# Last stage: the final section leaves the loop, and 24 of the 25 chunks are turned and stored beside it

## The edit

The loop of TensorE and of VectorE ends one section earlier, and the last section is written out behind it with `final=True`; the loop bounds less one and less two (`early`, `prior`) come from two more counters that VectorE computes in the sort stage and that both engines load at the head of the last stage. In the written-out section TensorE turns chunks 0 to 18 between the matmuls of its second and its third group; chunks 19 to 23 follow the section's product, and chunk 24, in a bank of its own, waits for the section's result to be added. VectorE finishes chunks 0 to 15 ahead of that addition, and 16 to 23 and then 24 behind it. The store is now three transfers: chunks 0 to 15, 16 to 23, and 24. GpSimd and ScalarE run as before.

```diff
@@ -607,6 +607,8 @@
             link(nc.vector.tensor_scalar(scount[:, 2:3], scount[:, 0:1], 0.5, 0.25, ALU.mult, ALU.add))
             link(nc.vector.tensor_scalar(scount[:, 2:3], scount[:, 2:3], MAGIC, -MAGIC, ALU.add, ALU.add))
             link(nc.vector.tensor_tensor(scount[:, 3:4], scount[:, 0:1], scount[:, 2:3], ALU.subtract))
+            link(nc.vector.tensor_scalar(scount[:, 4:5], scount[:, 0:1], -1.0, None, ALU.add))
+            link(nc.vector.tensor_scalar(scount[:, 5:6], scount[:, 0:1], -2.0, None, ALU.add))
             link(nc.vector.tensor_copy(sect_count[:, :], scount[:, :]))
             dve.wait_ge(sec_turned, 1)
             link(nc.vector.tensor_copy(basecol[:, :], bank[1][0:LO, 0:2]))
@@ -704,7 +706,7 @@
         return ctx.enter_context(nc.sbuf_tensor(name, shape, dt))
 
     k.sect = sb("sect", [1, 2, MAXSEC], I32)
-    k.sect_count = sb("sect_count", [1, 4], I32)
+    k.sect_count = sb("sect_count", [1, 6], I32)
     k.ident = sb("ident", [P, P])
     return k
 
@@ -1895,11 +1897,13 @@
                 load_slots(s)
             sp.wait_ge(slot_in, sections * 16)
             sp.nop(nofuse=True)
-            sp.wait_ge(result_set, 2)
-            sp.dma_start(out_dram[0:(NC - 1) * CN, :].rearrange("(c p) f -> p c f", p=CN), res[:, 0:NC - 1, :])\
-              .then_inc(result_out, 16)
+            for n, (c0, c1) in enumerate(((0, 16), (16, NC - 1))):
+                sp.wait_ge(result_set, 2 * n + 2)
+                sp.dma_start(out_dram[c0 * CN:c1 * CN, :].rearrange("(c p) f -> p c f", p=CN), res[:, c0:c1, :])\
+                  .then_inc(result_out, 16)
+            sp.wait_ge(result_set, 5)
             sp.dma_start(out_dram[(NC - 1) * CN:N, :], res[0:LAST, NC - 1, :]).then_inc(result_out, 16)
-            sp.wait_ge(result_out, 32)
+            sp.wait_ge(result_out, 48)
 
         @block.gpsimd
         def _(pool):
@@ -1968,12 +1972,20 @@
                 nc.tensor.matmul(bank[5][:, 0:BPC * DIM], ohT[:, :], bds[:, :, :].rearrange("n b w -> n (b w)"),
                                  start=True, stop=True).then_inc(shift_done, 1)
 
-            def section(s, first):
+            early = pe.value_load(k.sect_count[0:1, 4:5], min_val=NC - 1, max_val=MAXSEC - 3)
+            prior = pe.value_load(k.sect_count[0:1, 5:6], min_val=NC - 2, max_val=MAXSEC - 4)
+
+            def turn_out(c):
+
+                tile, at = (bank[5], 0) if c == NC - 1 else (bank[6 + c // 16], c % 16 * FEAT)
+                return nc.tensor.matmul(tile[0:CN, at:at + FEAT], acc[:, c, :], k.stack4[:, :], start=True, stop=True)
+
+            def section(s, first, final=False):
                 for g in range(NGR):
                     pe.wait_ge(mixed_set, s * NGR + (g + 1))
                     for b in range(g * GB, (g + 1) * GB):
                         if b >= 3 or not first:
-                            pe.wait_ge(sum_set, s * BPC + (b - 2))
+                            pe.wait_ge(sum_set, prior * BPC + (BPC + b - 2) if final else s * BPC + (b - 2))
                         nc.tensor.matmul(bank[b % 3][0:K, 0:NB * FEAT], t.bas[g][:, b - g * GB, :],
                                          t.mixed[g][:, b - g * GB, :, :].rearrange("p j f -> p (j f)"),
                                          start=True, stop=True).then_inc(sum_done, 1)
@@ -1981,6 +1993,13 @@
                         turn(s + 1)
                     if g == 1:
                         shift(s + 1)
+                    if g == 1 and final:
+                        pe.wait_ge(result_set, 1)
+                        for c in range(16):
+                            last = turn_out(c)
+                        last.then_inc(turned, 1)
+                        for c in range(16, 19):
+                            turn_out(c)
                 pe.wait_ge(sum_set, s * BPC + BPC)
                 if not first:
                     pe.wait_ge(acc_set, s)
@@ -1993,15 +2012,15 @@
             turn(0)
             shift(0)
             section(0, True)
-            with pe.Fori(1, sections) as s:
+            with pe.Fori(1, early) as s:
                 section(s, False)
-
-            pe.wait_ge(result_set, 1)
-            for c in range(NC):
-                last = nc.tensor.matmul(bank[6 + c // 16][0:CN, c % 16 * FEAT:(c % 16 + 1) * FEAT], acc[:, c, :],
-                                        k.stack4[:, :], start=True, stop=True)
-                if c in (15, NC - 1):
-                    last.then_inc(turned, 1)
+            section(early, False, final=True)
+
+            for c in range(19, NC - 1):
+                last = turn_out(c)
+            last.then_inc(turned, 1)
+            pe.wait_ge(result_set, 3)
+            turn_out(NC - 1).then_inc(turned, 1)
 
         @block.vector
         def _(dve):
@@ -2030,8 +2049,11 @@
                     k.bmask[:, :].unsqueeze(2).to_broadcast([CN, BPC, DIM]), ALU.mult))
                 dve.sem_inc(bds_set, 1)
 
-            def section(s, first):
-                link, count = links(dve, last_step, s * LAST_STEPS)
+            early = dve.value_load(k.sect_count[0:1, 4:5], min_val=NC - 1, max_val=MAXSEC - 3)
+            prior = dve.value_load(k.sect_count[0:1, 5:6], min_val=NC - 2, max_val=MAXSEC - 4)
+
+            def section(s, first, final=False):
+                link, count = links(dve, last_step, early * LAST_STEPS if final else s * LAST_STEPS)
                 if not first:
                     dve.wait_ge(slot_in, s * 16)
                 link(one_hot(t.oh))
@@ -2051,7 +2073,7 @@
                     hat_weights(nc, link, k, pos[:, b0:b1, :], t.hat[:, b0:b1, :, :], t.rise[:, b0:b1, :, :],
                                 t.fall[:, b0:b1, :, :], GB)
                     if not first:
-                        dve.wait_ge(sum_done, s * BPC - (NGR - 1 - g) * GB)
+                        dve.wait_ge(sum_done, prior * BPC + (g + 1) * GB if final else s * BPC - (NGR - 1 - g) * GB)
                     link(basis_group(nc, t, g, link))
                     link(mix_blocks(nc, t, rows[g], g, FEAT, 2))
                     dve.sem_inc(mixed_set, 1)
@@ -2060,8 +2082,10 @@
                     if g == 1:
                         if not first:
                             dve.wait_ge(out_done, s)
-                            link(add_out(s - 1))
+                            link(add_out(prior if final else s - 1))
                             dve.sem_inc(acc_set, 1)
+                            if final:
+                                dve.sem_inc(result_set, 1)
                         else:
                             dve.sem_inc(last_step, 1)
                             count[0] += 1
@@ -2073,21 +2097,27 @@
             link(nc.vector.tensor_tensor(k.x1[:, :, :], k.x1[:, :, :], bias.unsqueeze(1).to_broadcast([CN, NC, FEAT]),
                                          ALU.add))
             section(0, True)
-            with dve.Fori(1, sections) as s:
+            with dve.Fori(1, early) as s:
                 n = section(s, False)
                 assert n == LAST_STEPS, n
+            section(early, False, final=True)
+
+            def finish(n, tile, c0, c1):
+
+                dve.wait_ge(turned, n)
+                part = res[:, c0:c1, :]
+                link(nc.vector.tensor_tensor(
+                    part, tile[0:CN, 0:(c1 - c0) * FEAT].rearrange("n (c f) -> n c f", f=FEAT),
+                    k.inv_deg[:, c0:c1].unsqueeze(2).to_broadcast([CN, c1 - c0, FEAT]), ALU.mult))
+                link(nc.vector.tensor_tensor(part, part, k.x1[:, c0:c1, :], ALU.add))
+                dve.sem_inc(result_set, 1)
+
+            finish(1, bank[6], 0, 16)
             dve.wait_ge(out_done, sections)
             link(add_out(sections - 1))
-
             dve.sem_inc(result_set, 1)
-            for h, (c0, c1) in enumerate(((0, 16), (16, NC))):
-                dve.wait_ge(turned, h + 1)
-                part = res[:, c0:c1, :]
-                link(nc.vector.tensor_tensor(
-                    part, bank[6 + h][0:CN, 0:(c1 - c0) * FEAT].rearrange("n (c f) -> n c f", f=FEAT),
-                    k.inv_deg[:, c0:c1].unsqueeze(2).to_broadcast([CN, c1 - c0, FEAT]), ALU.mult))
-                link(nc.vector.tensor_tensor(part, part, k.x1[:, c0:c1, :], ALU.add))
-            dve.sem_inc(result_set, 1)
+            finish(2, bank[7], 16, NC - 1)
+            finish(3, bank[5], NC - 1, NC)
```

More of the change, by code:

```diff
@@ L276, in build_sort @@
         past = [sb(f"past{k}", [NC, MAXSEC], F32) for k in range(2)]
-        scount = sb("scount", [1, 4], F32)
+        scount = sb("scount", [1, 6], F32)
         pg = [sb(f"pg{k}", [LO, GT, HI], F32) for k in range(2)]
```

## The computation

```python
def spline_conv(x, row, col, basis, idx, W, b):
    z = jnp.einsum('ni,kio->nko', x, W).reshape(N * K, Fout)
    gathered = z[col[:, None] * K + idx]
    msg = jnp.einsum('es,eso->eo', basis, gathered)
    out = jax.ops.segment_sum(msg, row, num_segments=N)
    deg = jax.ops.segment_sum(jnp.ones_like(msg[:, 0]), row, num_segments=N)
    return out / jnp.maximum(deg, 1.0)[:, None] + b
...
new_pseudo = jnp.clip(pseudo + t[col] - t[row], 0.0, 1.0)
basis2, idx2 = spline_basis(new_pseudo)
return spline_conv(x, row, col, basis2, idx2, conv_w, conv_b)
...
x = x + _L1_gnn_ref(h, edge_index, edge_attr_3, ...)
```

## The kernel as it stood

| what | value |
|---|---|
| time, median of 3 runs | 3123.96 us (3120.92 to 3126.24) |
| the profiled execution | 3117.8 us, span 3116.1 us |
| busy in the span: PE, DVE, ACT, POOL | 60%, 56%, 17%, 64% |
| chain of waits in 2980 to 3116.1 us: POOL L1915, PE L1977, PE L1989, issue, DMA of `last_rows` | 19.3%, 17.6%, 16.4%, 12.2%, 8.6% |
| the same: PE L2001 | 6.7% |
| TensorE's mean granted clock | 0.812 of full speed |

### Profiler output for the unedited kernel

One profiled execution on the slowest core, in us unless ns is written; L12 is line 12 of the kernel. 1 busy time (PEld: TensorE's weight loads), 2 busy tenths in 40 slices (PEclk: granted clock), 3 DMA queues, 4 the chain that ended last, 5 costly groups with the idle time before them and its releaser, 6 DMA issues. The chain is left out here.

```text
span 3116.1 us, 44444 instructions
## 1 busy us (share of the span) xinstructions
PE 1855.2 (60%) x12379; PEld 1409.6 (45%) x12379; DVE 1737.5 (56%) x5756; ACT 537.7 (17%) x1484; POOL 1997.5 (64%) x2002
## 2 busy tenths in 40 slices
PE   6210000424444444429999999999983566666666
PEld 5210000314444433415566567777753545555554
DVE  6987666433333333346675666566446565666654
ACT  1000000100000000002323322332211222222221
POOL 0277777767777777767675665666301777777774
PEclk9999999985555555559999999999955787788777
DMA  4622222010000000022121111111100111111111
GB/s 145 210 79 80 85 87 61 4 36 15 15 15 15 15 13 15 15 37 54 45 56 42 46 43 42 43 43 44 44 19 10 18 16 18 18 18 18 18 18 14
DMA packets 114676, 126.55 MB, mean 41 GB/s; under 512 B 59783, under 2 KB 89782, under 8 KB 114423
## 3 DMA queue, kind: packets, MB, share of 16 engines
q1 hardware_dynamic: 51120, 88.33, 9.3%
q0 software_dynamic: 62944, 36.28, 7.2%
q10 hardware_dynamic: 548, 1.29, 0.1%
HBM read 100.57 MB, written 27.74 MB: 41 GB/s over the span
## 5 line engine op out<-in xcount | busy, mean ns | idle before, releaser
L1245 POOL DMA_INDIRECT mid_rows<-h1rows,next_index x525 | 535.0, 1019 | 314.8 <-issue 164.6
L1915 POOL DMA_INDIRECT last_rows<-node,next_index x525 | 518.8, 988 | 284.3 <-issue 279.2
L899 POOL DMA_INDIRECT drows<-load,posd x525 | 527.4, 1004 | 169.1 <-issue 159.3
L443 POOL DMA_INDIRECT slots<-rec,srow x392 | 399.8, 1020 | 251.9 <-issue 251.9
L1320 PE MATMUL mid_bank<-mid_sums,w 125*64 125x126 f32 x3200 | 456.8, 471 | 7.4 <-ACT mid_sums L1283 7.4
L1977 PE MATMUL last_bank<-last_mixed,last_bas 128*125 128x192 f32 x1050 | 293.0, 455 | 246.7 <-DVEq L2057 246.7
L959 PE MATMUL send_bank<-oh,bas 128*126 128x6 f32 x1050 | 223.9, 353 | 314.8 <-DVE bas L1035 314.8
L1977 PEld LDWEIGHTS last_bank<-last_mixed,last_bas 128*125 128x125 f32 x1050 | 261.1, 274 | 277.5 <-issue 249.4
L1309 PE MATMUL mid_bank<-mid_mixed,mid_bas 128*125 128x384 f32 x1050 | 351.9, 491 | 57.6 <-DVEq L1414 57.5
L1320 PEld LDWEIGHTS mid_bank<-mid_sums,w 125*64 125x64 f32 x3200 | 321.0, 164 | 136.8 <-ACT mid_sums L1283 15.4
L959 PEld LDWEIGHTS send_bank<-oh,bas 128*126 128x126 f32 x1050 | 222.7, 332 | 331.9 <-issue 331.7
(11 more groups left out here) (301 smaller groups left out, 2233.5 us busy)
## 6 DMA issues: line engine op xcount, KB each, us to landing
blkrow<-key_rows SPq DMA_DIRECT2D x28, 896.0 KB
drow<-drows SPq DMA_DIRECT2D x26, 798.0 KB, 4.6
lorow<-key_rows SPq DMA_DIRECT2D x28, 525.0 KB
drows<-empty_d SPq DMA_DIRECT2D x1, 10773.0 KB, 56.3
drows<-load,posd POOLq DMA_INDIRECT x525, 2.2
mid_rows<-h1rows,next_index POOLq DMA_INDIRECT x525
last_rows<-node,next_index POOLq DMA_INDIRECT x525, 2.5
slots<-rec,srow POOLq DMA_INDIRECT x392
```

The costliest lines, as they stand in the source:

```text
L443: nc.gpsimd.indirect_dma_start(slots_dram[:, :], bass.IndirectOffsetOnAxis(ap=srow[h][:, t:t + 1], axis=0), rec[h][:, t, :], None, bounds_ ...
L899: nc.gpsimd.indirect_dma_start(drows_dram[:, :], bass.IndirectOffsetOnAxis(ap=posd[g][:, b:b + 1], axis=0), load[g][:, b, :], None, bounds ...
L1245: nc.gpsimd.indirect_dma_start(rows[g][:, b, :], None, h1_dram[:, :], bass.IndirectOffsetOnAxis(ap=t.index[g][:, b:b + 1], axis=0)).then_i ...
L1915: nc.gpsimd.indirect_dma_start(rows[g][:, b, :], None, node3_dram[:, :], bass.IndirectOffsetOnAxis(ap=t.index[g][:, b:b + 1], axis=0)).the ...
```

## Timing with the edit

Change in run time: -0.34%.

The changed kernel takes 3110.12 us (median of 10 runs, 3108.48 to 3117.26) against 3124.39 us for the kernel before (10 runs beside them, 3117.30 to 3128.62). The ratio is 0.9966, 95% interval 0.9956 to 0.9975, which is 10.6 us less (7.8 to 13.7). The profiled execution has a span of 3108.4 us.

What follows compares the result with a forecast made beforehand. The prediction took one chain without overlap to bound the kernel's end: last product, addition, turning of all 25 chunks, scaling, store. Its terms, -8.8 - 2.0 + 0.5 + 0.3 = -10 us, gave 3114.0 us, in 3110 to 3118.

Steps and rivals of the forecast that it cites:

- From the product to VectorE's end, 8.8 us off: Behind the last section's product: VectorE would end near 3101.4 instead of 3110.23, taking 8.8 us off.
- The store, 2.0 us off by two thirds fewer packets: Kernel's end: about 1,110 instead of 3140 store packets would follow VectorE's last operation, saving 2 us.
- Early turning delays the third group by 0.5 us: Last section, TensorE: 38 moved records need 4.2 to 8.4 us, delaying the third group 0 to 2 us, taken as 0.5.
- Counters and register loads, 0.3 us: Two tiny counter operations and two register loads per engine would add perhaps 0.3 us.
- The rival that stood in the prediction: Written-out section: late instructions, costly register waits and wholly slow turning cost over 14 us, giving about 3130 us; slower: 0.03.

## Afterwards

### Why the prediction was right

The prediction expected 10 us off the end of the kernel, 3114.0 us in 3110 to 3118, as the sum of four terms. The measured 3110.12 us lies at the low edge of that range, the ratio of 0.9966 says 10.6 us (7.8 to 13.7), and the tail from the last section's second group to the end fell by 10.97 us, from 38.13 to 27.16. The forecast of the gain came out by its mechanism. That the time itself lies inside the range is in part luck: the kernel before, measured again later, took 7.2 us less (3117.23 us), and a ratio of 0.9966 on that would be 3106.6, below the range.

**Main cause.** Behind the last section's product everything used to follow one after another: the addition, the turning of all 25 chunks (9.14 us on TensorE), the scaling, and a store of 3140 packets. With the turning of 19 chunks put into TensorE's idle time before the third group, and that of five beside the addition, VectorE's last operation comes 2.79 us behind the product instead of 11.51: 8.7 us. The other 2.6 us are the store, two thirds of which go out under the last product. The form of the code has no part that shows: with the section only written out and all else as before the tail was 37.94 us and the time ratio 1.0006 (0.9997 to 1.0015).

**Term by term.**

- *From the product to VectorE's end, 8.8 us off.* Measured 8.7. Three steps make it: turning before the addition and chunk 24 alone gives 2.8 us (10.95 to 8.17 with all turning behind the product), moving 19 turnings ahead gives 5.4 (8.17 to 2.79), and 0.6 is the difference between the kernel before and the one with only the section written out (11.51 to 10.95), whose code behind the product is the same; TensorE's clock fell 2.4 us into the turning there and 1.9 us into it before. The scalings of 8 chunks and of one took 0.88 and 0.42 us, where 0.9 and 0.45 were forecast.
- *The store, 2.0 us off by two thirds fewer packets.* Measured 2.6 (5.87 to 3.24 us); this term was too small. With both transfers put back behind everything the same stretch took 5.84 us. The estimate counted packets; in the traces the whole 2.6 us show as time of issuing. The issue of the last, small transfer took 2.46 us before, right behind a transfer of 3024 rows, and 0.25 us now, with 1008 rows issued 0.56 us ahead of it, and the large transfer's own 0.41 us are gone from behind the last result. From the last issue's end to the end of the span it was 2.8 to 2.9 us in all six traces. Near its end about 13 KB move at 14 to 15 GB/s, about the last transfer of 101 rows, where 120 to 133 were reached just before; no run here changed that transfer. The Trainium skill, DMA: Bandwidth & Descriptors, "Anatomy of one DMA", describes a transfer issued by GpSimd as a nearly constant part, most of it the confirmation of the last write, and a part that grows with the bytes. By that rule a split saves only the second part, and for these stores of SyncE the traces agree that a part goes and a part stays: 2.6 of 5.87 us went. They don't agree in size: by that page's rate of 436 GB/s the 252 KB sent ahead would be worth 0.6 us, an estimate, and the measured 2.6 decide.
- *Early turning delays the third group by 0.5 us.* Measured 0.06: from the second group's start to the third's took 10.87 us before and 10.93 now. The 38 records took 5.39 us, inside the 4.2 to 8.4 that the prediction allowed, and left 0.93 us idle. It is free only for that reason: with 38 records more, the third group started 3.7 us later.
- *Counters and register loads, 0.3 us.* Too small to be seen in the time (ratio 1.0006 with only the section written out, counters and loads included), but there in the traces: TensorE's first ranking matmuls in the sort stage started at 128.88 us before and at 129.19 to 129.35 us in the five kernels with the two counter operations of 0.14 us each.
- *A term that the sum doesn't have.* The stretch from the third group's start to the product's end grew from 9.88 to 10.20 us. It is no price of the early turning: in the two kernels that turn nothing there it took 10.46 and 10.40 us, and with the stores put back together 9.96. The third group's matmuls begin at half clock in all of them, and the stretch goes by when the clock rises: 2.8 us into the group before the change, 3.6 now, and 4.0 in those two.

8.72 + 2.63 - 0.06 - 0.32 = 10.97, the whole difference of the tails.

**The rival that stood in the prediction**, late instructions of a section that runs once and costly waits on registers, would have shown in the kernel with only the section written out. Its tail was 0.2 us shorter than before, so there is nothing of it there. The rival's own sum is off, too: 14 us on top of 3114.0 make 3128 and not 3130.

**What stays open.** The medians differ by 14.3 us, 3.3 more than the tail. The interval of the ratio holds the tail's 11.0 and not the 14.3. Runs of one kernel spread over some 9 to 11 us, the median of the kernel before moved by 7.2 us from one series to the next, and in the profiled pair the changed kernel reached the tail 3.27 us *later*. No trace shows anything ahead of the tail to be faster by 3 us, and the kernel with the same sort stage and section form did not become faster. How much of the 3.27 us is the counters' is open as well: all five kernels with them end the sort stage's scatter 1.8 to 5.3 us later than the one trace without, and differ by 3.5 among themselves.

### What to carry to other kernels

At the end of a kernel, list what the last unit of work really has to precede, and do the rest in idle time ahead of it; read how large that time is (here 6.49 us before the third group), fill it and no more, since work beyond it is paid. The store cost more here where a large transfer stood right ahead of the last one: send what is ready early, and look in the trace at how long the last issue takes and at what rate its data moves. When runs spread by as much as the gain, measure between two events close to the change in each trace, and let a kernel with only the new form of the code settle the rest.

### What the runs showed of the hardware

**The granted clock fell while TensorE was fully busy.** In all these kernels the long run of turning (32-column matmuls, each with a new 128x126 weight load) was at full clock at first and then at half, with busy rows of 1.00 in the microseconds just before and after the fall. It fell 3.2 us behind the product in the kernel before (TensorE had been idle for 1.31 us of them), 3.9 us behind it with all turning there and no idle time, and after 6.8 us at the full level where chunks were turned twice. A record took about 0.12 us at the full level (32 in 3.7 us with all turning behind the product) and about 0.22 at half (18 in 3.9 us in the kernel before, between VectorE's two parts). The Trainium skill, TensorE: Matmul & The Clock Gate, "What's actually happening", ties the level to how busy the engine has been and puts the slow one behind idle time. The two levels agree with these rows. The fall does not, as far as the profile's busy share shows: it came with the share at 1.00 on both sides, and the rows decide. No run here shows what brought it down.

**The half level cost nothing where TensorE is not the limit.** The clock in the 40 slices of the page, before and after the change:

```profile
PEclk9999999985555555559999999999955787788777
```

```profile
PEclk9999999999999999999999999999965787788887
```

From about 700 to 1400 us the two executions differ by a factor of two, a difference that comes and goes between executions of one kernel (mean clocks of 0.81 and 0.93 both occur among the ten runs of the changed kernel). The stage there went from its first gather at 674.7 to its last at 1360.7 in one, 679.0 to 1365.1 in the other: 686.0 and 686.1 us. GpSimd was busy for 526.7 us of it in the first and TensorE for 318.8, so TensorE had room at either level.
